# TensorE's program of a 144-step scan: a counted loop replaced by straight-line code

**Profile.** The page is one execution under the profiler, slowest core; times in us unless marked ns, Lnnn a source line. Parts: engine busy times, 40 slices in busy tenths (PEclk is TensorE's granted clock), DMA queues, the critical chain, the costliest instruction groups (busy, mean ns, idle before and its releaser), DMA issues. The chain is left out here.

```text
span 1873.7 us, 42952 instructions
## 1 busy us (share of the span) xinstructions
PE 1649.1 (88%) x13554; PEld 1083.3 (58%) x13554; DVE 1386.5 (74%) x2482; ACT 836.1 (45%) x1490; POOL 1209.7 (65%) x1123
## 2 busy tenths in 40 slices
PE   7999999469989989899899899899899999398774
PEld 5666666236656656556566566566566665265773
DVE  4556555459969979879789789799799998286654
ACT  2555545224434434434344344344344444265566
POOL 6544420148868868868778688688688887462430
PEclk9999999779989989989999899899899999699997
DMA  3233232354534644545445364355355551431007
GB/s 120 64 87 86 70 88 77 95 100 97 115 73 107 117 75 108 111 71 108 104 93 100 90 112 95 75 115 104 87 115 99 99 114 37 114 104 30 1 1 202
DMA packets 176567, 171.47 MB, mean 92 GB/s; under 512 B 61557, under 2 KB 160368, under 8 KB 166788
## 3 DMA queue, kind: packets, MB, share of 16 engines
q1 hardware_dynamic: 171124, 167.95, 40.7%
q0 software_dynamic: 5120, 1.05, 0.6%
q10 hardware_dynamic: 144, 0.01, 0.0%
HBM read 139.74 MB, written 44.02 MB: 98 GB/s over the span
## 5 line engine op out<-in xcount | busy, mean ns | idle before, releaser
L777 POOL TENSOR_TENSOR keep<-S,route 128x512 f32<-128x512 f32 x576 | 607.1, 1076 | 0.0
L773 POOL TENSOR_TENSOR decayed<-S,brep 128x512 f32<-128x512 f32 x288 | 374.5, 1300 | 253.3 <-DVE S L936 223.6
L866 PEld LDWEIGHTS ps<-delta,KV 16*128 16x128 f32 x4608 | 308.9, 189 | 320.6 <-DVE delta L924 173.6
L866 PE MATMUL ps<-delta,KV 16*128 16x128 f32 x4608 | 422.0, 301 | 76.8 <-issue 53.5
L930 DVE TENSOR_TENSOR ps<-ps,route 128x512 f32<-128x512 f32 x576 | 399.8, 694 | 93.9 <-ACT ps L802 85.2
L802 ACT ACTIVATE ps<-ps 128x512 f32<-128x512 f32 x288 | 167.6, 582 | 675.4 <-PE ps L866 675.4
L936 DVE TENSOR_TENSOR S<-ps,keep 128x1024 f32<-128x1024 f32 x288 | 352.6, 1224 | 26.0
L850 PE MATMUL ps<-KV,consts_sb 128*128 128x512 f32 x576 | 299.8, 602 | 17.1 <-DVE zero L961 17.1
L920 DVE TENSOR_TENSOR ps<-ps,S 128x512 f32<-128x512 f32 x288 | 202.6, 704 | 59.2 <-DVE S L936 48.6
L854 PE MATMUL ps<-zero 128*128 128x512 bf16 x576 | 224.4, 390 | 0.0
L278 POOL DMA_INDIRECT xcat<-emb_dram,rel_g x128 | 127.8, 999 | 120.8 <-DVE xcat L302 80.9
(11 more groups left out here) (174 smaller groups left out, 1669.2 us busy)
## 6 DMA issues: line engine op xcount, KB each, us to landing
brep<-beta_dram SPq DMA_DIRECT2D x288, 256.0 KB, 4.8
kvb_dram<-opb SPq DMA_DIRECT2D x144, 96.0 KB
route<-route_dram SPq DMA_DIRECT2D x72, 128.0 KB, 2.9
out_dram<-held SPq DMA_DIRECT2D x36, 256.0 KB, 3.1
keyT_dram<-kT SPq DMA_DIRECT2D x18, 256.0 KB, 2.4
beta_dram<-kvb_dram SPq DMA_DIRECT2D x18, 256.0 KB
KV<-kvb_dram SPq DMA_DIRECT2D x288, 16.0 KB
KV<-kvb_dram SPq DMA_DIRECT2D x36, 128.0 KB
```

The costliest lines, as they stand in the source:

```text
L773: nc.gpsimd.tensor_tensor(decayed[:, X], S[:, at(1, X)], brep[:, (r // 2) % 2, r % 2, X * UNIT:(X + 1) * UNIT], ALU.mult).then_inc(decayed ...
L777: nc.gpsimd.tensor_tensor(grouped(keep[:, at(a, X)]), grouped(S[:, at(a, X)]), weight(r, 1, a, X), ALU.mult).then_inc(keep_ready, 1)
L866: mm = nc.tensor.matmul(ARG[a][X][:, u * P:(u + 1) * P], KV[32 * c:32 * c + 16, r // TG, r % TG, 2 * X + m, :], delta[32 * c:32 * c + 16, ...
```

**Timings so far.**

| what | value |
|---|---|
| time, median of 3 | 1878.46 us (1871.96 to 1882.34) |
| the profiled execution: time, span | 1875.47 us, 1873.7 us |
| PE busy | 1649.1 us (88%), 13554 matmuls and as many weight loads |
| DVE busy | 1386.5 us (74%), 2482 instructions |
| ACT busy | 836.1 us (45%), 1490 instructions |
| POOL busy | 1209.7 us (65%), 1123 instructions |
| instruction queue q8 | 121 packets, 1.98 MB |
| instruction queue q14 | 58 packets, 0.48 MB |

**Computes.**

```python
def step(S, inp):                       # S: [batch, 4 blocks, 32, 32]
    logits_t, k_t, v_t, beta_t, q_t = inp
    _, idx = jax.lax.top_k(logits_t, TOP_K)
    mask = jnp.zeros_like(logits_t).at[rows, idx].set(1.0)
    sm = jax.nn.softmax(logits_t, axis=-1)
    uw = mask * sm
    uw = uw / (uw.sum(-1, keepdims=True) + 1e-08)
    kn = k_t / (jnp.linalg.norm(k_t, axis=-1, keepdims=True) + 1e-06)
    retrieved = jnp.einsum('bnij,bnj->bni', S, kn)
    delta = v_t - retrieved
    outer = delta[..., :, None] * kn[..., None, :]
    S_upd = jnp.tanh(beta_t[..., None] * S + outer)
    w = uw[..., None, None]
    S_new = (1.0 - w) * S + w * S_upd
    Sq = jnp.einsum('bnij,bj->bni', S_new, q_t)
    block_out = Sq * (Sq * jax.nn.sigmoid(Sq))
    return (S_new, jnp.einsum('bn,bnd->bd', sm, block_out))
```

**Change tried.** PE's loop over bodies becomes a Python loop, so that all nine bodies are written out one after the other and every semaphore count and buffer choice is a constant. The matmuls, their operands and their order stay as they are. The programs of DVE, ACT, POOL and SP keep their loops.

```diff
-                    with pe.Fori(0, BODIES - 1) as i:
-                        body(i, False)
-                    body(BODIES - 1, True)
+                    for i in range(BODIES):
+                        body(i, i == BODIES - 1)
                     retrieve(T, 0, 1)
```

**Forecast.** It took the scan as bounded by the PE, ACT and DVE dependence cycle, broken at PE's seven jumps back. 1878 less 80 gives 1798 us, plus 28 us for DVE's exposed jumps: 1826 us, range 1797 to 1850.

**Effect.** Faster: a run takes 4.3% less time than it did.

The kernel takes 1798.17 us (median of 4 runs, 1795.56 to 1799.78) against 1879.99 us (4 runs, 1871.96 to 1882.34): a ratio of 0.957, 95% interval 0.954 to 0.960. The profiled execution has a span of 1796.1 us, 77.6 us shorter than before.

The account below looks back on a forecast made before the run.

Parts of the forecast that it names:

- A rhythm of 3.87 us for each half step that breaks only where PE jumps back: In the scan, PE, ACT and DVE depend in a cycle: tanh starts 3.87 us apart, except 12.92 and 6.27 at PE's jump.
- The size of the gain before anything comes back: At PE's seven jumps back in the scan, two tanh intervals lose 11.45 us each time, about 80 us in all.
- the row that was taken as the measure: Profiled jump of PE's scan loop: tanh intervals of 12.92 and 6.27 us, 11.45 us more than two ordinary ones.
- The subtraction alone: Whole kernel: 1878 less 80 gives 1798 us, before any cost comes back.
- Straight-line code keeps up: At the loop's exit PE runs into written-out code without a stall, interval 3.87 us; seven jumps become such transitions.
- PE's clock belongs to the price: At each scan jump, idle PE loses clock, 2.4 us (6.27 less 3.87); counted within the way to no gain.
- the term for what comes back: At seven pass ends, DVE's jump, so far under PE's stall, exposes an estimated 4 us each, together 28 us.
- The reason given for the term: DVE's program is longer (2482 against 1123 working instructions); the second instruction queue's 0.48 MB was taken for its code read anew.

**Why the prediction was right in its direction and 28 us off in its size.**

The main cause: PE's loop jumped back seven times to code that was no longer held near the engine and had to be brought in again, and each time the scan lost about 11 us, 77.2 us in all (10.4 to 11.5 at a jump, by the tanh intervals of the trace before). The branch instruction that jumps back lasted 6.08 to 6.40 us each time, with two packets of code coming in meanwhile, and 0.08 us at the loop's exit. The scan from first to last tanh became 76.9 us shorter (1188.94 to 1112.07), which is the whole gain of the span, 77.6 us. With each body in a loop that runs once, so that there is no jump back, the kernel took 1798.95 us against 1798.17 us for the straight-line code. With seven jumps back to an instruction just executed it took 1796.33 us.

What held:

- *A rhythm of 3.87 us for each half step that breaks only where PE jumps back.* The straight-line kernel keeps 3.87 us at every pass end. With three jumps instead of seven, and all counts still in registers, the time was 1834.18 us, near 1798 + 3 x 11.0 = 1831, and the rhythm broke at the three jumps alone.
- *The size of the gain before anything comes back: seven times 11.45, 80 us.* It was 77.2 us; the row that was taken as the measure is one of the longer jumps. The subtraction alone gave 1798 us, which is what was measured; that it hits to the microsecond is luck, for it takes off 2.8 us too much, and the kernel before varies by 10 us from run to run.
- *Straight-line code keeps up.* The transition at the old loop's exit, which had no stall, showed it rightly: 128 more steps of the code now run so.
- *PE's clock belongs to the price.* Of the 11.0 us, 7.6 are idle PE (53.5 us over seven jumps) and the other 3.4 come while PE regains its pace; the mean granted clock was 0.72 in the 18 us around a jump and is 1.00 now.

The forecast was 1826 us in a range of 1797 to 1850, and the measured time lies 1 us above the lower end, where nothing comes back. The step that failed was the term for what comes back: DVE's jump was said to have been hidden under PE's and to cost 4 us at each of seven jumps once PE no longer stalled, 28 us. It measured 0. At the pass ends of the kernel after, the tanh intervals are 3.87 to 3.88 us; DVE's next instruction comes 0.22 us after its jump, and its next work starts 0.03 us behind the tanh. The reason given for the term, that the second instruction queue's 0.48 MB were DVE's code being read anew on each pass, was wrong: the code that comes anew through this queue is, by its timing, that of SP, which issues the transfers, waits 2.4 to 2.9 us at each of its jumps and is not on the path. With DVE's body four times as long, the queue moved 0.64 MB and DVE's jump did stall, by 2.69 us, which cost the scan 5.2 us. So a DVE stall of about the size that was assumed exists, but a body of 16 steps is short enough on DVE to be held, and one of 64 is not. PE's body of 16 steps is not held: the first instruction queue moved more with the loop (1.98 MB) than with every step written out (1.59 MB), where a held body would have moved far less.

The trace could have told this. In the kernel before, DVE's next instruction after its jump started at 1062.8 us, 0.22 us after the branch at 1062.53, and the same at each of its seven jumps: the 9.01 us that DVE then waited for the tanh hid no stall of its own. POOL's jump at the loop's exit, with 0.59 us of idle time, already showed a jump that costs nothing. And two instruction queues with 1.98 and 0.48 MB for the same number of passes do not say how often, or which, program is read.

The Trainium skill, "Runtime: NRT & Kernel Launch", section "Instruction fetch mechanics", says that code is fetched ahead purely in sequence and that a taken branch whose target lies outside the two pages then held forces a fetch before the engine goes on; it gives 128 KiB of instruction memory for PE and 32 KiB for most others. On the branch the runs agree, by the two packets that come in during PE's jump. On the sizes they agree for PE with the 128 KiB: PE's straight-line code moved 1.39 MB between 400 and 1500 us, about 142 steps, so that 16 steps are some 157 KB, more than that. PE's loop in the embedding stage, 656 instructions a pass and an estimated 41 KB (157 KB are 2496 instructions), jumps back in 0.21 to 0.24 us, though that is more than two of the Trainium skill's pages of 16 KiB; here the measurement decides. For the other engines the Trainium skill's 32 KiB does not settle it. DVE's long body was read for 112 steps more than the short one and moved 0.16 MB more, so that 16 steps (334 instructions) are an estimated 23 KB, less than the 32 KiB, and they are held. But SP's 371 instructions a pass, by the same measure an estimated 26 KB, are less too and are read anew. The Trainium skill has no price for the stall; here it was 7.6 us of idle PE and 11.0 us of scan.

What stays open: how long a body may be before its jump costs something. On PE the limit lies between 656 instructions a pass (0.21 to 0.24 us for a jump) and 2581 (6.08 us and more); no scan with a PE loop of fewer steps was run. ACT's and POOL's bodies of 16 steps (202 and 138 instructions) are followed within 0.24 us of each jump, like DVE's. Why SP's, hardly longer than DVE's, is read anew is not shown.

**What to carry to other kernels.**

Look where a loop's passes meet: an engine that idles on "issue" at that period pays for a jump back, and the price here was a fixed one for each jump, so write the body out, or let more work stand in each pass. See how long the loop's branch instruction lasts and when the engine's next instruction starts: 0.2 us here when the body was held, 2.4 us and more when it was not, also on an engine whose stall lay hidden under another's. Do it first for the engine with the most instructions in its body (here PE). For an engine with a short body, or one that waits for others anyway, it brings nothing, and lengthening a loop's body can make a free jump cost something. Take the loop's exit, or another engine's jump, as the measure of what straight-line code and a held body do before adding a cost that no row shows.

**What was not expected of the hardware.**

- A loop of two passes over an instruction just executed, seven times on PE, costs nothing that can be measured (1796.33 against 1798.17 us), while a jump over a 16-step body costs 11.0 us.
- A DVE wait of 2.69 us became 5.2 us of scan: PE then stood idle for 2.02 us, its granted clock averaged 0.76 in the 14 us around the stall, and the half step that followed was 2.6 us too long as well.
- At a jump back PE waits twice, 6.0 to 6.2 us before the first four loads and 2.2 to 2.8 us before the next four.
- SP reads its loop's code anew at each of six jumps and waits 2.4 to 2.9 us for it (371 instructions a pass), while DVE with 334 goes on after 0.22 us.
- On PE the branch instruction itself lasts through the wait (6.08 to 6.40 us). On DVE and SP it takes 0.05 to 0.07 us, and the wait follows it.
